# Moving the table matmul, the gathers and the last tiles of a mixture-of-experts kernel

### Which function is being tuned?

```python
x = x + tanh(g_xattn[0]) * xattn(layernorm(x), ctx, desc_router, W_q, b_q, token_to_sets)
x = x + tanh(g_ffn[0]) * moe(layernorm(x), gate_w, gate_b, fc1_w, fc1_b, fc2_w, fc2_b, alpha)
```

```python
logits = xf @ gate_w + gate_b
top_val, top_idx = top_k(logits, 2); score = softmax(top_val)
y = sum over the two of  score * alpha[e] * (gelu(xf @ fc1_w[e] + fc1_b[e]) @ fc2_w[e] + fc2_b[e])
```

### What does the change do?

Five things move; the arithmetic is the same but for three column rows.

1. The matmul of line 697 goes from behind tile 0 to behind tile 1. On VectorE `table_rest` is cut up: `table_cols` (what `is_col` needs) stays behind tile 0's splits, the copy of the fetch indices and the rest stand between tile 1's two splits, and `table_adds` behind them.
2. GpSimd's gather of tile i + 5 stands in front of add i. The gather of tile 4 no longer waits for the indices of the adds.
3. The last three of the eight column rows of group 3 go from ScalarE to GpSimd.
4. Weight unit 3 is made behind tile 3 and not tile 2; the low parts of units 2 and 3 stand between the splits of the following tile.
5. In the last five tiles (`LATE = 5`) TensorE does the second half of fc2 of tile i - 2 first, then four chunks of fc1. In the last one all of fc2(37) comes ahead of fc1's second half. ScalarE weighs first there, and VectorE adds the bias of tiles 36 to 38 one tile sooner.

```diff
-        units_of_tile = {1: (2,), 2: (3,)}
+        LATE = 5
+        units_of_tile = {1: (2,), 3: (3,)}
...
-                pe.wait_ge(onehots, min(g + 1, NG - 1))
+                pe.wait_ge(onehots, g + 1)
...
+            def late_tile(i, w, w_1, w_2):
+                for c in range(FC // 2, FC):
+                    fc2_alone(i - 2, c, w_2)
+                for c in range(FC // 2):
+                    fc1_alone(i, c, w)
+                if i == TILES - 1:
+                    for c in range(FC):
+                        fc2_alone(i - 1, c, w_1)
+                for c in range(FC // 2, FC):
+                    fc1_alone(i, c, w)
+                    if i < TILES - 1:
+                        fc2_alone(i - 1, c - FC // 2, w_1)
...
-                if i == 0:
+                if i == 1:
                     pe.wait_ge(cols_ready, 2)
                     pe.matmul(bank[6][:, 0:TILES], tokens_at[:, :], is_col[:, :], start=True, stop=True).then_inc(fetch_ps, 1)
...
-            column_rows(3, (0, 1, 2, 3))
+            column_rows(3, ((0, 1), (2, 3), (4,)))
...
             for i in range(TILES):
-                if i == TILES - 1:
+                if i >= TILES - LATE:
                     weigh(i - 2)
                 gelu(i, 0)
-                if 2 <= i < TILES - 1:
+                if 2 <= i < TILES - LATE:
                     weigh(i - 2)
+                if i == TILES - 1:
+                    weigh(i - 1)
                 gelu(i, 1)
                 for k in units_of_tile.get(i, ()):
                     weights_hi(k, unit_regions(k))
-            for i in range(TILES - 2, TILES):
-                weigh(i)
+            weigh(TILES - 1)
...
             for i in range(TILES):
                 if i + 1 < TILES:
                     fetch(i + 1)
-                if i >= 2:
+                if 2 <= i < TILES - 1:
                     add_bias(i - 2)
                 split(i, 0)
+                if i >= TILES - 2:
+                    add_bias(i - 1)
+                if i == 1:
+                    table_fetch()
+                    table_rest()
+                for k in units_of_tile.get(i - 1, ()):
+                    if k < 4:
+                        weights_lo(k, unit_regions(k))
                 split(i, 1)
                 if i == 0:
-                    table_rest()
+                    table_cols()
+                if i == 1:
                     table_adds()
                 for k in units_of_tile.get(i, ()):
-                    weights_lo(k, unit_regions(k))
-            for i in range(TILES - 2, TILES):
-                add_bias(i)
+                    if k >= 4:
+                        weights_lo(k, unit_regions(k))
+            add_bias(TILES - 1)
...
             column_rows(2, range(0, 4))
+            column_rows(3, range(5, 8))
...
             pool.wait_ge(fetch_ready, 2)
-            pool.wait_ge(add_at_ready, 1)
+            fetch_rows(NXG)
             for i in range(TILES):
-                if i + NXG < TILES:
-                    fetch_rows(i + NXG)
+                if i + NXG + 1 < TILES:
+                    fetch_rows(i + NXG + 1)
+                if i == 0:
+                    pool.wait_ge(add_at_ready, 1)
                 add_tile(i)
```

More of the change, by code:

```diff
@@ L647, in regions, with fc1_alone, fc2_alone @@
                 return [(at[2 * j], at[2 * j + 1]) for j in range(n)]
-            def final_tile(i, w, w_1, w_2):
-                for c in range(FC // 2, FC):
[L652 to L667, removed]
-            def tile(i, w, w_1, w_2):
-                if i == TILES - 1:
-                    return final_tile(i, w, w_1, w_2)
+            def fc1_alone(i, c, w):
+                ops1 = fc1_operands(c, w[0])
+                for k in range(KC):
+                    for op in ops1[k]:
+                        pe.lower_ap(op, for_matmul_weights=True)
+                fc1(i, c, ops1)
+            def fc2_alone(i, c, w):
+                ops2 = fc2_operands(c, w[1])
+                for op in ops2:
+                    pe.lower_ap(op)
+                fc2(i, c, ops2)
+            def late_tile(i, w, w_1, w_2):
+                for c in range(FC // 2, FC):
+                    fc2_alone(i - 2, c, w_2)
[8 more added lines that the diff above has]
+                        fc2_alone(i - 1, c - FC // 2, w_1)
+            def tile(i, w, w_1, w_2):
+                if TILES - LATE <= i < TILES:
+                    return late_tile(i, w, w_1, w_2)
+                if i == TILES:
+                    for c in range(FC):
+                        fc2_alone(i - 1, c, w_1)
+                    return
+                if i > TILES:
+                    return
                 for c in range(FC):
@@ L768, in route_exp, with column_rows @@
                 op.then_inc(gexp_ready, 1)
-            def column_rows(g, tiles):
+            def column_rows(g, pieces):
                 act.wait_ge(slots_ready, g + 1)
@@ L774, in column_rows @@
                     act.wait_ge(row_ready, g)
-                for q in tiles:
-                    for j in (2 * q, 2 * q + 1):
+                for piece in pieces:
+                    for j in piece:
                         op = act.activation(at_col[g][:, j, :], iota[:, :], ACT.Square, bias=place_f[:, g, 0, j:j + 1], scale=-1.0)
                     op.then_inc(squared, 1)
[L779 to L784, removed]
+                squares_done[0] += len(pieces)
+                for n, piece in enumerate(pieces):
+                    act.wait_ge(squared, squares_done[0] - len(pieces) + n + 1)
+                    t = g * GT + piece[0] // 2
+                    part = at_col[g][:, piece[0]:piece[-1] + 1, :].rearrange("p j q -> p (j q)")
+                    op = act.activation(part, part, ACT.Relu, bias=token[:, t:t + 1], scale=minus_token[:, t:t + 1])
                 op.then_inc(act_onehots, 1)
@@ L849, in _ @@
             route_exp(3)
-            column_rows(2, (2, 3))
-            column_rows(3, (0, 1, 2, 3))
+            column_rows(2, ((4, 5), (6, 7)))
+            column_rows(3, ((0, 1), (2, 3), (4,)))
             act.wait_ge(units_ready, 2)
@@ L1241, in table_found, with table_cols, table_fetch @@
                 v.wait_ge(vec_step, done.up(3))
+            def table_cols():
+                v.tensor_reduce(per_tile[:, 0, :], found_a, AX.X, ALU.add).then_inc(vec_step, 1)
+                at = done.up()
+                v.tensor_tensor(begun, ends, by_tile(of_expert[:, 2, :]), ALU.mult).then_inc(vec_step, 1)
+                done.up()
+                v.wait_ge(vec_step, at)
+                v.tensor_tensor(col_f[:, :], per_tile[:, 0, :], iota_t[:, :], ALU.add).then_inc(vec_step, 1)
+                v.wait_ge(vec_step, done.up())
+                v.tensor_scalar(is_col[:, :], col_f[:, :], iota_p[:, 0:1], None, ALU.is_equal).then_inc(cols_ready, 1)
+            def table_fetch():
+                v.wait_ge(fetch_ps, 2)
+                v.tensor_copy(fetch_at[:, PER_RANK:TILES], bank[6][:, PER_RANK:TILES]).then_inc(fetch_ready, 1)
             def table_rest():
-                v.tensor_reduce(per_tile[:, 0, :], found_a, AX.X, ALU.add).then_inc(vec_step, 1)
-                v.tensor_tensor(begun, ends, by_tile(of_expert[:, 2, :]), ALU.mult).then_inc(vec_step, 1)
                 v.tensor_reduce(per_tile[:, 1, :], found_b, AX.X, ALU.add).then_inc(vec_step, 1)
-                v.wait_ge(vec_step, done.up(3))
-                v.tensor_tensor(col_f[:, :], per_tile[:, 0, :], iota_t[:, :], ALU.add).then_inc(vec_step, 1)
                 v.tensor_reduce(per_tile[:, 2, :], begun, AX.X, ALU.add).then_inc(vec_step, 1)
                 v.wait_ge(vec_step, done.up(2))
-                v.tensor_scalar(is_col[:, :], col_f[:, :], iota_p[:, 0:1], None, ALU.is_equal).then_inc(cols_ready, 1)
                 v.scalar_tensor_tensor(out=real[:, :], in0=iota_t[:, :], scalar=-float(P), in1=per_tile[:, 1, :],
@@ L1265, in table_adds @@
             def table_adds():
-                v.wait_ge(fetch_ps, 2)
-                v.tensor_copy(fetch_at[:, PER_RANK:TILES], bank[6][:, PER_RANK:TILES]).then_inc(fetch_ready, 1)
                 v.wait_ge(fetch_ready, 2)
@@ L1472, in column_rows @@
                 pool.wait_ge(slots_ready, g + 1)
+                if g == NG - 1:
+                    pool.wait_ge(row_ready, g)
                 for j in picked:
@@ L1476, in column_rows @@
                                             ALU.is_equal, ALU.mult)
-                    if j == (GT * 2 if g < NG - 2 else GT) - 1:
+                    if j == (GT if g == NG - 2 else GT * 2) - 1:
                         op.then_inc(onehots, 1)
```

### What does the profiler show before the change?

How to read it: one execution, slowest core, us unless ns; L and a number is a source line. 1 busy time by engine, 2 the same in 40 slices (tenths; PEclk the granted TensorE clock), 3 DMA queues, 4 the chain that set the end, 5 groups by cost and what they waited for, 6 DMA issues and landing times.

```text
span 315.7 us, 9126 instructions
## 1 busy us (share of the span) xinstructions
PE 255.0 (81%) x3075; PEld 237.8 (75%) x3075; DVE 213.7 (68%) x701; ACT 178.8 (57%) x495; POOL 142.9 (45%) x119
## 2 busy tenths in 40 slices
PE   3999351242679989999999699999999999999920
PEld 3998341231669978999998699999999999999910
DVE  3898999896656785866786667677768555555400
ACT  2145878775516766567666646856685454545410
POOL 2121168945210566346456633635464646562330
PEclk9999755555659999999999999999999999999985
DMA  6999999974400244444444655443544445446310
GB/s 172 347 371 378 377 375 380 367 265 172 102 19 20 52 68 87 85 71 71 68 73 67 88 83 69 61 79 70 87 70 85 76 80 86 72 67 69 36 20 13
DMA packets 47262, 41.04 MB, mean 130 GB/s; under 512 B 23570, under 2 KB 43795, under 8 KB 47091
## 3 DMA queue, kind: packets, MB, share of 16 engines
q1 hardware_dynamic: 39088, 29.75, 32.1%
q0 software_dynamic: 7488, 10.39, 21.7%
q10 hardware_dynamic: 642, 0.33, 0.4%
HBM read 26.10 MB, written 9.37 MB: 112 GB/s over the span
## 4 chain that ended last, share of the span: by engine, by line
PE 27%; DMA 26%; issue 15%; DVE 11%; POOL 4%; ACT 3%; POOLq 0%; ACTq 0%; DVEq 0%; SPq 0%
DMA out_dram<-xn,add_at 23%; PE bank L614 14%; PE bank L630 12%; POOL out_dram L1508 2%; DMA xs<-xrows,fetch_at 2%; POOL xs L1500 2%; DMA xTp<-xs 1%; DVE wreg L1059 1%; ACT rows L875 1%; DVE xs L1029 1%; DVE rows L1050 1%; DVE earlier L1103 1%; ACT xn L777 1%; DVE gmark L1093 1%; DVE rows L1423 1%
## 5 line engine op out<-in xcount | busy, mean ns | idle before, releaser
L614 PE MATMUL bank<-xTp,wreg 128*128 128x128 f16 x1872 | 157.4, 223 | 5.4 <-DMA xTp<-xs 4.6
L630 PE MATMUL bank<-wreg,rows 128*128 x936 | 151.2, 274 | 0.0
L614 PEld LDWEIGHTS bank<-xTp,wreg 128*128 x1872 | 132.9, 100 | 14.6 <-DMA xTp<-xs 6.4
L875 ACT ACTIVATE rows<-bank,maskbias 128x128 f32<-128x128 f32 x312 | 88.6, 369 | 59.7 <-PE bank L614 32.5
L1508 POOL DMA_INDIRECT out_dram<-xn,add_at x39 | 65.9, 1690 | 98.6 <-ACT xn L883 63.2
L630 PEld LDWEIGHTS bank<-wreg,rows 128*128 128x128 f16 x936 | 79.4, 98 | 4.1
L1423 DVE TENSOR_SCALAR rows<-rows 128x512 f16<-128x512 f32 x78 | 36.8, 472 | 49.8 <-ACT rows L875 41.0
L1500 POOL DMA_INDIRECT xs<-xrows,fetch_at x39 | 46.7, 1196 | 29.1 <-issue 21.2
L1425 DVE SCALAR_TENSOR_TENSOR rows<-rows 128x512 f16<-128x512 f32 x78 | 54.0, 693 | 2.7
L1288 DVE SCALAR_TENSOR_TENSOR wreg<-wreg (+1 forms) x16 | 36.7, 2293 | 14.2 <-ACT wreg L804 11.9
L883 ACT ACTIVATE xn<-xn,maskbias 128x256 f32<-128x256 f32 x39 | 20.0, 513 | 32.3 <-DVE xn L1414 32.1
(11 more groups left out here) (201 smaller groups left out, 205.9 us busy)
## 6 DMA issues: line engine op xcount, KB each, us to landing
wreg<-in_L_ffn_fc_w_dram SPq DMA_DIRECT2D x16, 1024.0 KB, 13.6
xrows<-rows SPq DMA_DIRECT2D x4, 528.0 KB, 6.5
xs<-in_x_dram SPq DMA_DIRECT2D x4, 512.0 KB, 8.7
out_dram<-xs SPq DMA_DIRECT2D x4, 512.0 KB, 8.1
xs<-in_L_ffn_fc_b_dram SPq DMA_DIRECT2D x1, 1024.0 KB, 6.1
xs<-xrows,fetch_at POOLq DMA_INDIRECT x39
out_dram<-xn,add_at POOLq DMA_INDIRECT x39
xTp<-xs SPq DMA_TRANSPOSE x38
```

The lines of the kernel that those rows point to most:

```text
L614: mm = pe.matmul(put, w, xT[:, i % NX, x_part, k, :], start=(k == 0 and n == 0), stop=(k == KC - 1 and n == 2))
L630: mm = pe.matmul(yb, h, w, start=(c == 0 and n == 0), stop=(c == FC - 1 and n == 2))
L875: op = act.activation(h32[i % 2][:, f * P:(f + 1) * P], bank[2 * (i % 2) + half][:, c * P:(c + 1) * P], ACT.Gelu, bias=b1cur[:, i % NX, f: ...
```

### What were the times without the change?

| what | us |
|---|---|
| median of 3 timed runs | 321.17 |
| lowest and highest of them | 318.71, 322.14 |
| the profiled execution, its own time | 317.56 |
| its span, from first to last instruction | 315.7 |
| busy: PE, DVE, ACT, POOL | 255.0, 213.7, 178.8, 142.9 |
| last add issued (line 1508) | 305.26 |

### What happened to the run time?

Faster: a run takes 4.5% less time than it did.

The changed kernel takes 306.19 us in the median of 4 runs (304.13 to 307.92) where the kernel before takes 321.65 (318.71 to 325.47, one run more than the three behind the 321.17 above): ratio 0.9546, 95% interval 0.944 to 0.9651. The forecast was 306.5, range 302 to 312. The profiled execution took 304.13 with a span of 302.2, against 317.56 and 315.7.

What follows compares the result with a forecast made beforehand. TensorE, busy 255.0 of 315.7 us, was taken as the bound. Terms -6.65 - 5.7 + 0.6 - 1.1 = -12.9 took the profiled 317.56 to 304.7; the middle between that and 308.3 gave 306.5, range 302 to 312.

Steps and rivals of the forecast that it cites:

- Step 1: Table matmul behind tile 1: tile 2 starts at 88.75, not 95.40; gain 6.65 us, 2.3 of it clock and tile shape.
- Step 2: Gather one tile sooner: all 5.7 us lost to late transposes in tiles 2 to 36 should go; bounds 2.5 to 5.9.
- step 4: Unit 3 made later on VectorE: split(5, 0) comes late for TensorE, a charge of 0.6 us (0 to 2.5).
- Rival (b): Transposes stay late because DMAs are slow, not issued late: half of 5.7 us stays, 309.4 us; chance 0.11.
- Step 3: Three column rows to GpSimd: table 0.65 us sooner, first gather only 0.3 sooner, counted inside step 1.
- Rival (c): Shared port: GpSimd's column rows and VectorE's two-input instructions block each other, all 2.5 us later, 309 us; chance 0.05.
- Step 5: Tail from fc1(38) to the last add: gain 1.1 us (0 to 1.5).
- the two cases: Profiled-to-median gap of 3.6 us: unrelated to the steps, median 308.3; lost in late transposes and half clock, 304.7.
- Rival (d): Serial adds on GpSimd become the bound: 4.90 us apart against TensorE's 5.31, 0.4 us of room; slower, chance 0.04.

Runs made afterwards that it cites:

- filled wait: Kernel before with 72 matmuls of 128 columns on the identity ahead of TensorE's wait for `is_col`: median 317.56 us against 320.77, ratio 0.9875.
- TensorE relieved: Changed kernel with the second of fc2's three matmuls left out: span 303.4 us, runs 305.15 and 305.26.
- unit 3 early: Changed kernel with weight unit 3 made behind tile 2 again: median 306.57 us, profiled execution 309.05.
- the column rows: Changed kernel with the three column rows of group 3 on ScalarE again: median 306.49 us, span 306.9.
- step 1 alone: Kernel before with the table matmul behind tile 1 and VectorE's table cut up: median 320.69 us, ratio 0.9889.
- step 2 alone: Kernel before with the gather of tile i + 5 before add i, gather 4 not waiting for add indices: median 312.72 us, ratio 0.9769.

### Why was the prediction right?

- **Step 1** was to bring tile 2 from 95.40 to 88.75; it came at 87.89. Tile 1 started 0.6 sooner than forecast. Tile 0 took 4.5 us and not 5.17, since the clock rose at 82.4, while it ran. Tile 1 took 4.0, as forecast, and the moved matmul 0.03 where 0.25 was charged. The filled wait shows 2.6 us for the clock. The 0.9 us over the forecast is luck of this execution: from the start of tile 0 to that of tile 2 it took 9.0 us, and 9.4 to 9.6 in the five other profiles with the step and all of fc2, where the forecast has 9.6 (79.14 to 88.75) and the kernel before 16.3. Of tile 0's 48 matmuls 33 ran at half clock here, 45 and 43 in the two profiles of the kernel before, and 43 to 47 in all others. So the count of slow matmuls that varies from run to run, which the Trainium skill states ("TensorE: Matmul & The Clock Gate", Part 1), is seen, at the size of a us.
- **Step 2** was to win 5.7, less 0.6 for step 4. From tile 2 to fc1(38) the change won 12.73 - 7.51 = 5.2. That one tile more of lead removes the waits is shown by the step alone. The reason given, late and not slow, is shown in part: the lead of 8 us was too short, but the transfers that outran it were slow ones too, as tile 17 shows. Rival (b) had the cause half right, and the lead covers it.
- **Step 3** was to bring the table 0.65 us sooner and the first gather 0.3. In the profiled execution it won nothing: the gather waited for `xrows`, whose landing came 0.4 us later than in the profile of before. The four other profiles with the step show no such wait: there tile 0 starts 11.9 to 12.0 us after VectorE's cast of the places, and 12.1 to 12.2 in the eight without it. So the step is worth 0.2 us, and what limits it is VectorE, slowed by 0.4 us, and not the landing. Rival (c) had this real part; the prediction read line 1050 alone, where it doesn't show, and not GpSimd's rows beside it.
- **Step 4** was charged 0.6 for the place of unit 3. TensorE did wait for split(5, 0) behind it, 0.36 us from matmul to matmul, and tiles 7 and 8 begin 0.45 and 0.31 late. But the charge missed the other half of the step: without the low parts between the splits, TensorE waits 2.2 us. Beside steps 1 and 2 the step is a gain, and the credit is the low parts', not unit 3's place.
- **Step 5** was to win 1.1 and won 0.83.
- The profiled execution: -12.9 forecast, -13.4 measured. The median fell 15.5 us, more than the profiled one, which fits one of the two cases that the prediction gave: the timed runs of before lost their gap in late transposes, which step 2 takes away. By that case alone the median would be 304.7. It is 306.19, 2.1 over the changed kernel's own profiled execution, so the closeness to 306.5, the middle of two cases, is partly luck. No trace was kept of the timed runs; what other profiles show is a chain of adds that fell behind (2.7 and 2.9 us) and a tile 0 at half clock to its end (0.6).
- **Rival (d)** was mis-sized. It took 4.90 from one pair of adds, which is usual for adds in a row (4.88 in the changed kernel), but single ones take up to 6.3 us to land, and with TensorE relieved the chain needs 5.1 to 5.2. "0.4 us of room" was 0.1 to 0.2. The profiled execution of the change stayed short of that edge. The two of unit 3 early and of the column rows, with the same order of adds and tail, went over it near the end: the last add comes 13.5 and 13.7 us after fc1(38) starts, and 10.86 here. The next gain on TensorE would have been lost whole. The sum of steps was also less safe than it looked: step 1 alone is not clear of no change (ratio 0.9889), step 2 alone wins 2.3%, and both with the rest 4.5%.

No version here that computes the whole result beats the changed kernel clearly.

### What carries over to other kernels?

When an engine waits for a transfer, look at what stands ahead of its issue in the issuing queue: here a gather stood behind an add that waited for another add's landing, and moving it one place took 8 us off the median by itself. Give a transfer the lead that its slowest case needs, not its usual one. A gain early in a pipeline counts only if what stands behind it has room, so look at the tiles behind it as well. Price a chain of serial transfers in a run in which it is the bound; its mean in a kernel that something else holds is the pace of that other thing.

### What was not expected?

Taking 25 us of work from the busiest engine changed the span from 302.2 to 303.4: here an engine 83% busy (5.30 us a tile) and a serial chain of DMAs (5.1 to 5.2) were balanced to within 4%, and the page's busy shares show only the first. And a wait of 4.5 us on TensorE cost 2.6 us beyond its own length, through the clock.
